# A fused MoE-attention-MoE layer on eight cores: the first store of score maxima moves ahead of later loads, selections and maxima alternate in halves, the roped queries' product moves behind the next block's first product, and GpSimd makes the queries' low parts

## The chip, the cores and the metric

The program runs on the 8 NeuronCores of one Trainium2 chip. Each batch (2) is split over four cores; a core makes the keys and values of its whole batch and the queries of a quarter of the rows (512 of 2048). The metric is the device time, in microseconds, of the slowest core. Engines are named as in the profile: PE (TensorE; PEld is its weight load), DVE (VectorE), ACT (ScalarE), POOL (GpSimd), SP (SyncE, which here only issues DMAs).

## The reference, cut to what matters

```python
def _L0_attn_ref(x, wq, bq, wqc, bqc, wqr, bqr, wkv, bkv, wkr, bkr, wkc, bkc, wv, bv, wo, bo):
    cq = _gelu(x @ wq + bq)                 # x: [2, 2048, 256]; cq, ckv: 64 wide
    q_c = cq @ wqc + bqc
    q_r = x @ wqr + bqr                     # 128 wide, roped
    ckv = _gelu(x @ wkv + bkv)
    k_r = x @ wkr + bkr
    k_c = ckv @ wkc + bkc
    v = (ckv @ wv + bv).reshape(b, s, H, HD).transpose(0, 2, 1, 3)     # 16 heads of 16
    q_r = _apply_rope(q_r, cos, sin)        # x * cos + rotated(x) * sin
    k_r = _apply_rope(k_r, cos, sin)
    q = _gelu(jnp.concatenate([q_c, q_r], axis=-1)).reshape(b, s, H, HD).transpose(0, 2, 1, 3)
    k = _gelu(jnp.concatenate([k_c, k_r], axis=-1)).reshape(b, s, H, HD).transpose(0, 2, 1, 3)
    scores = jnp.einsum('bhqd,bhkd->bhqk', q, k) * scale
    scores = jnp.where(causal[None, None], -jnp.inf, scores)
    attn = jax.nn.softmax(scores, axis=-1)
    out = jnp.einsum('bhqk,bhkd->bhqd', attn, v)
    return out.transpose(0, 2, 1, 3).reshape(b, s, E) @ wo + bo

x = x + 0.5 * _L0_ffn_ref(_layernorm(x), ...)     # 8 experts; those with a gate over 0.5
x = x + _L0_attn_ref(_layernorm(x), ...)
x = x + 0.5 * _L0_ffn_ref(_layernorm(x), ...)
```

## The kernel before, in words

Every engine's program is written out by hand, with semaphores between them; nothing is reordered. The stages in order of time: a router and the experts of the few chosen rows; then the **blocks**, four passes over 512 keys each (PE line 1073 on, DVE from line 1443); then the **stack stage**, the first part of the list `STEPS` that `attention_steps` makes; then scores, exponentials and values, head group after head group; then the output projection and the own rows' experts.

Keys and queries are kept as a high part (rounded) and a low part (what rounding dropped). A 64-row half of the stacked tensors holds, for each head pair, 16 rows of high, 16 of high or low, and 16 of the other, so that one product gives the sum of the three terms; a selection (`select`, lines 1061 and 1062, weights `selects`) copies high and low rows to their places in PSUM, and ACT writes them to `ks` (lines 845 and 887). Heads come in four groups g of four. Groups 0 and 1 are the plain heads (`ks0`, `qs0`), 2 and 3 the roped ones (`ks1`, `qs1`).

The softmax's maximum is found ahead of the scores: for each group and each of four query tiles, PE makes a 128x512 product of `qs` and `ks` (line 1051, "a maximum's product"), and DVE reduces it (line 1437; line 1440 where the causal mask is added). When a group's maxima are complete, DVE folds them (`m_fold`, lines 1489 and 1492), POOL splits them (line 764), PE turns them (`m_turn`, line 1165), DVE copies them to `mrow` (line 1498), and SP stores `mrow` into two rows of `qs` (line 627). The group's scores (line 1178) wait for that store.

In a block PE does, in this order: the first product (`cc`, line 1083), the transposes of the next block (1039), some of the maxima of the tile before, plain keys (1091), values (1095), plain queries (1103), values, maxima, roped keys (1113, into bank 7), maxima, the selections of the plain keys, and then the roped queries (1121), into bank 7 again. For that last one PE waits until DVE has read the roped keys out of bank 7: one `by_cos` and two `by_sin` instructions (lines 1474 and 1478), which multiply by cos and sin. Ahead of those, DVE makes the plain queries from `gel_q` and `high_q` (line 1459, two instructions of 64 partitions): rows 32 to 47 of each half become minus the low part, the others the high part. DVE then reads the roped queries the same way, POOL adds (`gel_r`, line 730), ACT applies gelu and rounds (836, 839), and POOL subtracts for the low parts (741).

The order of the maxima within the blocks is the tuple of three slices in `EARLY`; a bank can be written again when its last reader is done:

```python
early.append((steps[:2 * n], steps[2 * n:3 * n], steps[3 * n:]))
```

In the stack stage, `stack n` makes and copies the eight selections of block n of the roped keys, `stack_q` the eight of the roped queries. SP stands in line for: the values, the queries and all stacked parts; then a branch; then `wo`, `bo` and four loads of `x_own` (lines 615 to 618); then the stores of maxima, group by group.

## Time and profile before

| | |
|---|---|
| time, median of 3 runs | 344.06 us (343.01 to 344.53) |
| the profiled execution | 343.07 us |
| its span on the slowest core | 341.6 us (the eight cores: 337.0 to 341.6) |
| busy in the span | PE 270.1 us (79%), DVE 199.1 (58%), ACT 140.6 (41%), POOL 54.7 (16%) |
| mean granted clock of the cores | 0.897 to 0.908 |

The span is that of the slowest core, from its first to its last instruction; the time outside it is 343.07 - 341.6 = 1.5 us. Granted clock is the share of full speed that TensorE's clock was granted (1.0 is 2.4 GHz, 0.5 is 1.2 GHz). A busy PE is not PE at its peak, since matmuls overlap and their ends are modelled.

### The profile page before, as it was taken

The page shows a single profiled execution, that of the slowest core. Times are in us where ns is not written, and L with a number is a line of the kernel's source. Part 1 is how long each engine was busy: PE and PEld are TensorE (multiplying, and loading weights), DVE is VectorE, ACT ScalarE, POOL GpSimd, SP SyncE. Part 2 cuts the span into 40 slices and gives each one's busy share as a digit, 9 for nine tenths or more (in the row PEclk, how much of TensorE's full clock was granted, in tenths as well). Part 3 has the DMA queues.
Part 4 walks back from the last instruction along what each step waited for, and adds up shares of the span by engine and source line. Part 5 has one row for each costly group of instructions (what it writes and reads, how often), then busy time and mean ns, then how long its engine had stood idle before and what let it go on. Part 6 is the DMA issues. An engine that isn't in the chain of part 4 may idle for free.

```text
span 341.6 us, 4673 instructions; the slowest of 8 cores (337.0 to 341.6 us)
## 1 busy us (share of the span) xinstructions
PE 270.1 (79%) x1671; PEld 173.7 (51%) x1671; DVE 199.1 (58%) x506; ACT 140.6 (41%) x207; POOL 54.7 (16%) x88
## 2 busy tenths in 40 slices
PE   0296159408896969599739999999999899988995
PEld 0232137204563636366426765666567445765673
DVE  1742855600657576867818888888888001227775
ACT  0156200004663634347516455454644577632100
POOL 9710040410132323261000030000000000001000
PEclk9999558955998989969959999999999989989999
DMA  5998640143020100000040000000000000000000
GB/s 157 248 286 198 156 115 0 36 125 124 0 61 3 61 0 0 0 0 2 1 108 3 0 2 3 2 0 5 2 0 2 4 0 2 1 2 1 15 17 31
DMA packets 13211, 15.14 MB, mean 44 GB/s; under 512 B 1926, under 2 KB 10638, under 8 KB 13168
## 3 DMA queue, kind: packets, MB, share of 16 engines
q1 hardware_dynamic: 12800, 14.00, 15.3%
q0 software_dynamic: 384, 0.80, 0.8%
q8 instruction: 15, 0.25, 0.3%
q14 instruction: 12, 0.10, 0.1%
HBM read 11.70 MB, written 3.80 MB: 45 GB/s over the span
## 4 chain that ended last, share of the span: by engine, by line
PE 69%; DVE 13%; DMA 6%; issue 4%; POOL 3%; ACT 3%; SPq 1%; DVEq 0%; POOLq 0%
PE psum L1051 12%; PE psum L1178 11%; PE psum L1194 9%; PE psum L1262 7%; PE psum L974 4%; PE psum L1083 3%; PE psum L959 3%; DMA qs<-mrow 3%; DVE by_sin L1478 2%; DVE qs L1459 2%; PE psum L1095 2%; DMA xs<-xn_d 2%; PE psum L1062 2%; PE psum L1061 2%; PE psum L1181 2%
## 5 line engine op out<-in xcount | busy, mean ns | idle before, releaser
L878 ACT ACTIVATE prob<-psum 128x1024 f32<-128x1024 f32 (+15 forms) x86 | 69.4, 846 | 57.6 <-PE psum L1181 57.4
L1437 DVE TENSOR_REDUCE pmax<-psum 128x1 f32<-128x512 f32 x96 | 61.8, 684 | 21.5 <-PE psum L1051 20.8
L1051 PE MATMUL psum<-ks,qs 128*128 128x512 f32 x160 | 65.5, 471 | 3.3 <-DVE by_sin L1478 0.8
L1178 PE MATMUL psum<-qs,ks 128*128 128x32 f32 (+15 forms) x256 | 53.8, 323 | 8.0 <-DMA qs<-mrow 7.9
L1178 PEld LDWEIGHTS psum<-qs,ks 128*128 128x128 f32 x256 | 44.4, 193 | 19.3 <-DMA qs<-mrow 9.2
L1440 DVE CUSTOM_DVE_ANT_0 unread_max<-psum,mask_q 128x512 f32<-128x512 f32 x64 | 42.5, 687 | 10.8 <-PE psum L1051 10.5
L1194 PE MATMUL psum<-prob,vg 128*17 128x512 f32 (+15 forms) x512 | 38.0, 401 | 0.0
L1051 PEld LDWEIGHTS psum<-ks,qs 128*128 128x128 f32 x160 | 28.1, 195 | 17.6 <-issue 7.8
L1262 PE MATMUL psum<-wet_r,ks 128*128 128x512 f32 x96 | 26.4, 422 | 0.0
L1262 PEld LDWEIGHTS psum<-wet_r,ks 128*128 128x128 f32 x96 | 18.0, 196 | 4.7 <-issue 0.9
L1181 PE MATMUL psum<-mask_right,mask_left 128*128 128x32 bf16 (+1 forms) x172 | 19.5, 192 | 0.0
L1194 PEld LDWEIGHTS psum<-prob,vg 128*17 128x17 f32 x512 | 10.7, 97 | 17.1 <-issue 9.9
L1450 DVE TENSOR_TENSOR vg<-psum,bv_s 128x256 f32<-128x256 f32 x16 | 6.1, 420 | 22.1 <-PE psum L1095 22.1
L940 PE MATMUL psum<-ident,xs 128*128 128x128 f32 x32 | 6.2, 357 | 14.9 <-DVE xs L1280 14.9
L764 POOL TENSOR_TENSOR mhl<-nmax,mhl 128x16 f32<-128x16 f32 x4 | 0.9, 222 | 106.5 <-DVE mhl L1492 106.5
L1039 PE MATMUL psum<-ident,xs 128*128 128x128 f32 x32 | 5.4, 326 | 13.2 <-DMA xs<-xn_d 13.2
L940 PEld LDWEIGHTS psum<-ident,xs 128*128 128x128 f32 x32 | 5.0, 186 | 17.0 <-issue 14.1
L1181 PEld LDWEIGHTS psum<-mask_right,mask_left 128*128 128x128 bf16 x172 | 10.2, 101 | 6.0 <-issue 4.8
L1039 PEld LDWEIGHTS psum<-ident,xs 128*128 128x128 f32 x32 | 4.8, 174 | 15.8 <-issue 15.8
L974 PE MATMUL psum<-wet_r,xh_a 128*128 128x512 f32 x32 | 12.3, 471 | 0.2 <-DVE xl_a L1346 0.2
L845 ACT ACTIVATE ks<-psum,cols_s 128x1024 fp32r<-128x1024 f32 x8 | 8.6, 1111 | 5.4 <-PE psum L1062 5.3
L730 POOL TENSOR_TENSOR gel_r<-by_cos,by_sin 128x640 f32<-128x640 f32 x4 | 6.2, 1539 | 25.7 <-DVE by_sin L1478 25.7
(198 smaller groups left out, 394.2 us busy)
## 6 DMA issues: line engine op xcount, KB each, us to landing
xs<-x_dram SPq DMA_DIRECT2D x4, 512.0 KB, 8.6
wet_s<-wet_dram SPq DMA_DIRECT2D x4, 512.0 KB, 13.4
xn_d<-xs SPq DMA_DIRECT2D x4, 512.0 KB, 9.7
xs<-xn_d SPq DMA_DIRECT2D x4, 512.0 KB, 7.2
cos_s<-cos_t_dram SPq DMA_DIRECT2D x4, 256.0 KB, 3.2
sin_s<-sin_t_dram SPq DMA_DIRECT2D x4, 256.0 KB, 3.8
x_d<-x_dram SPq DMA_DIRECT2D x1, 512.0 KB, 12.7
x_own<-x_d SPq DMA_DIRECT2D x4, 128.0 KB, 4.1
```

Of the source, the lines that this page charges most:

```text
L878: act.activation(prob[:, prob_slot(g, i), 2 * p:2 * p + 2, 0:unit.width], psum[:, 2 * p:2 * p + 2, 0:unit.width], ACT.Exp, scale=SCALE).th ...
L940: last = pe.transpose(psum[:, 2 * (n % 2) + k, t * P:(t + 1) * P], xn_of(TPB * n + t)[:, k * P:(k + 1) * P], ident[:, :])
L959: last = pe.matmul(psum[0:NE, 4 + n % 2, :], wrt_s[:, k, :], xnT_of(n)[:, k, :], start=(k == 0), stop=(k == KT - 1))
L974: last = pe.matmul(psum[:, q % RING, :], x_of(u, x, k), wet_r[:, w, k, c * BLK:(c + 1) * BLK], start=(n == 0), stop=(n == 3 * KT - 1))
L1051: pe.matmul(psum[:, slot.bank, :], qpair(g, h // 2)[:, h % 2, a * P:(a + 1) * P], kpair(g, h // 2)[:, c * BLK:(c + 1) * BLK], start=True, ...
L1083: last = pe.matmul(psum[:, 6, :], wcq_s[:, k, :], rows[:, k, :], start=(k == 0), stop=(k == KT - 1))
L1178: pe.matmul(psum[:, 2 * p + x, at:at + Q - OWN * j], kpair(g, p)[:, j * P:(j + 1) * P], qpair(g, p)[:, x, OWN * j:Q], start=(at == 0), sto ...
L1181: last = pe.matmul(first_columns(psum[:, 2 * p + x, :], unit), mask_left[:, :], mask_right[:, :].unsqueeze(1).to_broadcast([P, len(unit.ti ...
L1194: last = pe.matmul(psum[h * VW:h * VW + VC, 6, OWN * j:Q], vg[:, j, g * HG + h, :], prob[:, prob_slot(g, i), h, at:at + Q - OWN * j], star ...
L1262: last = pe.matmul(psum[:, q % RING_OWN, :], (xh_e, xl_e)[x][:, k, a * P:(a + 1) * P], wet_r[:, w, k, c * BLK:(c + 1) * BLK], start=(n == ...
L1437: dve.reduce_max(best, psum[:, slot.bank, :], AX_X).then_inc(c_read, 1)
L1440: dve.tensor_tensor_reduce(out=unread_max[:, slot.n % 2, :], in0=psum[:, slot.bank, :], in1=mask_q[:, :], scale=1.0, scalar=LOWEST, op0=AL ...
```

## The change

- **SP**: the store of group 0's maxima moves ahead of the wait and the branch in front of `wo`, `bo` and `x_own`. The other three stores stay behind them.
- **PE, blocks**: the product of the roped queries of block n moves behind the first product of block n+1 (after block 3 it stands alone). The maxima in a block move: 2, 0 and 2 at the three places in block 1, 4, 2, 2 in block 2 and 5, 2, 2 in block 3 (before: 2, 1, 1; 4, 2, 2; 6, 3, 3); the middle ones now stand ahead of the plain queries, the last ones ahead of the roped keys. Three of tile 2's go behind the blocks.
- **DVE, blocks**: it reads the roped queries of block n at the head of block n+1, and its reads of maxima and values follow PE's order. The pair at line 1459 is gone.
- **ACT and POOL**: ACT rounds `gel_q` straight into `qs0`, in two instructions of 64 partitions instead of one of 128 into `high_q`. POOL subtracts in place on rows 32 to 47 and 96 to 111 (two instructions of 16 partitions by 512 elements for each block), between its low keys and the low roped parts of the block before. The sign of the low rows turns over in both `qs0` and `selects`.
- **Stack stage**: `stack` and `stack_q` come in halves (four selections and one ACT copy each), with two maxima behind each half of `stack`. `stack_q 0`, three maxima of group 1 and `m_turn 0` come before `stack_q 1` and eight more; before, it was four maxima, all of `stack_q`, `m_turn 0` and eight.

```diff
-SELECTS = ((0, 0, 1.0), (0, 2, -1.0), (1, 1, 1.0), (2, 0, 1.0), (2, 1, 1.0), (3, 2, -1.0))
+PLACED = ((0, 0, 0), (2, 2, 4), (4, 6, 8), (5, 7, 9))
+SELECTS = ((0, 0, 1.0), (0, 2, 1.0), (1, 1, 1.0), (2, 0, 1.0), (2, 1, 1.0), (3, 2, 1.0))
...
-        early.append((steps[:2 * n], steps[2 * n:3 * n], steps[3 * n:]))
-    last = max_steps(0, [QT - 1])
-    order = last[:4]
-    for n in range(NBLK):
-        order += [("stack", n)] + last[4 + 3 * n:7 + 3 * n]
-    order += [("m_fold", 0)]
+        early.append((steps[:PLACED[n][0]], steps[PLACED[n][0]:PLACED[n][1]], steps[PLACED[n][1]:PLACED[n][2]]))
+    last = max_steps(0, [QT - 2])[PLACED[QT - 1][2]:] + max_steps(0, [QT - 1])
+    start = len(last) - 4 * NBLK
+    order = last[:start]
+    for n in range(2 * NBLK):
+        order += [("stack", n)] + last[start + 2 * n:start + 2 * n + 2]
+    order += [("m_fold", 0), ("stack_q", 0)]
...
-    for _ in range(4):
+    for _ in range(3):
         take()
-    order += [("stack_q",), ("m_turn", 0)]
+    order += [("m_turn", 0), ("stack_q", 1)]
...
+            for e in STEPS:
+                if e[0] == "m_turn" and not e[1]:
+                    store_maxima(*e[1:])
...
+            def low_queries(n):
...
+                for x in range(2):
+                    rows = slice(HALF * x + 2 * HD, HALF * x + 3 * HD)
+                    query = qs0[rows, :, x, n * OWN_BLK:(n + 1) * OWN_BLK]
+                    pool.wait_ge(bs["high_q"], 2 * n + x + 1)
...
+                    pool.tensor_tensor(query, gel_q[rows, :, :], query.bitcast(F32), ALU.subtract).then_inc(bs["query"], 1)
+                pool.wait_ge(bs["query"], 2 * n + 2)
...
-                act.copy(high_q[:, :, :], gel_q[:, :, :]).then_inc(bs["high_q"], 1)
+                for x in range(2):
+                    half = slice(HALF * x, HALF * (x + 1))
+                    act.copy(qs0[half, :, x, n * OWN_BLK:(n + 1) * OWN_BLK], gel_q[half, :, :]).then_inc(bs["high_q"], 1)
...
+            def turned_queries(n):
...
+                pe.wait_ge(bs["by"], BY * n + BY // 2)
+                for k in range(KT):
+                    last = pe.matmul(own_view(psum[:, ROT_BANK, 0:OWN_BLK]), wr2_s[:, k, 0, :],
+                                     own_columns((xnT4, xnT_other)[n % 2][:, k, :]), start=(k == 0), stop=(k == KT - 1))
+                last.then_inc(bs["rot_mm"], 1)
...
                 last.then_inc(bs["cc_mm"], 1)
+                if n:
+                    turned_queries(n - 1)
                 if n + 1 < NBLK:
                     turn_block(n + 1)
...
             for n in range(NBLK):
                 first, second, third, _ = EARLY[n]
+                if n:
+                    rope(n - 1, 1)
                 for e in first:
                     maxima(e)
```

PE at the end of block 1 and in block 2, before. The first row is the last of eight selections; 1121 is the roped queries of block 1, 1083 the first product of block 2:

```order
L1062 MATMUL psum<-part,selects 128x512
L1121 MATMUL psum<-xnT_other,wr_s 128x128 x2
L1083 MATMUL psum<-xnT,wcq_s 128x512 x2
L1039 MATMUL psum<-ident,xs 128x128 x8
L1051 MATMUL psum<-ks,qs 128x512 x4
L1091 MATMUL psum<-ccT,wc_s 128x512
L1095 MATMUL psum<-wv_s,ccT 128x256 x2
L1103 MATMUL psum<-ccT,wq_s 128x128 x4
L1095 MATMUL psum<-wv_s,ccT 128x256 x2
L1051 MATMUL psum<-ks,qs 128x512 x2
L1113 MATMUL psum<-xnT,wr_s 128x512 x2
```

The same place in the changed kernel (1085 is the selection, 1114 the first product, 1100 the roped queries of block 1, 1074 a maximum's product):

```order
L1085 MATMUL psum<-part,selects 128x512
L1114 MATMUL psum<-xnT,wcq_s 128x512 x2
L1100 MATMUL psum<-xnT_other,wr_s 128x128 x2
L1062 MATMUL psum<-ident,xs 128x128 x8
L1074 MATMUL psum<-ks,qs 128x512 x4
L1124 MATMUL psum<-ccT,wc_s 128x512
L1128 MATMUL psum<-wv_s,ccT 128x256 x2
L1074 MATMUL psum<-ks,qs 128x512 x2
L1138 MATMUL psum<-ccT,wq_s 128x128 x4
L1128 MATMUL psum<-wv_s,ccT 128x256 x2
L1074 MATMUL psum<-ks,qs 128x512 x2
L1148 MATMUL psum<-xnT,wr_s 128x512 x2
```

The roped queries stand behind the first product instead of ahead of it, and two maxima have moved in between the values and the plain queries.

PE around the turn of group 0's maxima, before (1165 is the turn, 1178 the first scores; `part_q` marks the selections of the roped queries, of which the last two of eight are shown):

```order
L1051 MATMUL psum<-ks,qs 128x512 x7
...
L1061 MATMUL psum<-part_q,selects 128x512
L1062 MATMUL psum<-part_q,selects 128x512
L1165 MATMUL psum<-ident,mhl 8x128 x4
L1051 MATMUL psum<-ks,qs 128x512 x8
L1178 MATMUL psum<-qs,ks 128x512 x2
```

And in the changed kernel (1193 is the turn, 1206 the first scores; of each half of the selections the last ones are shown):

```order
L1074 MATMUL psum<-ks,qs 128x512 x2
...
L1084 MATMUL psum<-part_q,selects 128x512
L1085 MATMUL psum<-part_q,selects 128x512
L1074 MATMUL psum<-ks,qs 128x512 x3
L1193 MATMUL psum<-ident,mhl 8x128 x4
...
L1084 MATMUL psum<-part_q,selects 128x512
L1085 MATMUL psum<-part_q,selects 128x512
L1074 MATMUL psum<-ks,qs 128x512 x8
L1206 MATMUL psum<-qs,ks 128x512 x2
```

The turn now has four of the eight selections and three maxima ahead of it, where it had all eight and four maxima.

SP from the last table load on, before (`qs<-mrow` is the store of maxima, two DMAs for each group):

```order
L589 DMA sin_s<-sin_t_dram 128x512
L549 TENSOR_LOAD count_i
L613 COMPARE_AND_BRANCH
L613 UNCONDITIONAL_BRANCH
L615 DMA wo_s<-wo_dram 128x2x256
L616 DMA bo_s<-bo_dram 128x256
L618 DMA x_own<-x_d 32x4x256 x4
L627 DMA qs<-mrow 2x2x512 x8
L632 DMA out<-x_own 128x256 x4
```

And in the changed kernel:

```order
L590 DMA sin_s<-sin_t_dram 128x512
L613 DMA qs<-mrow 2x2x512 x2
L550 TENSOR_LOAD count_i
L626 COMPARE_AND_BRANCH
L626 UNCONDITIONAL_BRANCH
L628 DMA wo_s<-wo_dram 128x2x256
L629 DMA bo_s<-bo_dram 128x256
L631 DMA x_own<-x_d 32x4x256 x4
L613 DMA qs<-mrow 2x2x512 x6
L640 DMA out<-x_own 128x256 x4
```

The first two of the eight stores have moved ahead of the branch and of the six loads.

## Rows read from the trace of the kernel before

**Rows 1.** Stretches: length; PE, PEld, DVE, ACT, POOL busy (count); granted clock; DMA share; GB/s.

```profile
108.40:112.30 3.90, 3.84 (x10) 2.28 (x11) 1.06 (x4) 0.00 (x0) 1.38 (x1) 0.62 0.07 15
146.10:152.20 6.10, 6.00 (x14) 4.53 (x15) 3.10 (x6) 3.73 (x5) 4.45 (x4) 0.50 0.00 0
160.10:163.20 3.10, 1.85 (x5) 0.86 (x6) 3.03 (x13) 0.48 (x1) 0.22 (x1) 1.00 0.00 0
170.30:176.40 6.10, 0.00 (x0) 0.00 (x0) 0.90 (x4) 0.01 (x1) 0.00 (x0) 0.50 0.62 153
180.00:203.00 23.00, 23.00 (x199) 15.80 (x198) 19.47 (x46) 13.41 (x14) 3.00 (x5) 1.00 0.01 2
```

**Rows 2.** Waits from 92 to 177 us: total us, times, longest.

```profile
PE psum L1121 <- DVE by_sin L1478: 11.6, 4, 3.6
```

**Rows 3.** Timeline of blocks 0 to 2: start, us, engine, instruction, [idle before <-releaser].

```profile
93.60 0.71 PE L1121 MATMUL psum<-xnT,wr_s 128*128 128x128 f32 x4 [1.35 <-DVE by_sin L1478]
94.15 1.88 PE L1083 MATMUL psum<-xnT_other,wcq_s 128*128 128x512 f32 x4
...
101.37 0.62 ACT L867 CAST high_q<-gel_q 128x512 fp32r<-128x512 f32 x1
...
103.04 0.40 PE L1061 MATMUL psum<-part,selects 128*128 128x512 f32 x1
...
103.35 1.30 POOL L741 TENSOR_TENSOR ks<-gel_r,ks 128x512 fp32r<-128x512 f32 x1 [2.41 <-ACT ks L839]
...
103.86 2.20 DVE L1459 SCALAR_TENSOR_TENSOR qs<-gel_q,cols_s,high_q 64x512 fp32r<-64x512 f32 x2
...
104.17 2.12 ACT L845 ACTIVATE ks<-psum,cols_s 128x1024 fp32r<-128x1024 f32 x2 [0.70 <-PE psum L1062]
...
104.67 0.40 PE L1062 MATMUL psum<-part,selects 128*128 128x512 f32 x1
106.09 0.75 DVE L1474 SCALAR_TENSOR_TENSOR by_cos<-psum,br_s,cos_s 128x512 f32<-128x512 f32 x1
106.87 1.53 DVE L1478 SCALAR_TENSOR_TENSOR by_sin<-psum,br_s,sin_s 64x512 f32<-64x512 f32 x2
...
108.46 1.22 PE L1121 MATMUL psum<-xnT_other,wr_s 128*128 128x128 f32 x4 [3.39 <-DVE by_sin L1478]
...
109.47 2.81 PE L1083 MATMUL psum<-xnT,wcq_s 128*128 128x512 f32 x4
```

**Rows 4.** Timeline of the start of the stack stage.

```profile
145.32 0.73 DVE L1478 SCALAR_TENSOR_TENSOR by_sin<-psum,br_s,sin_s 64x128 f32<-64x128 f32 x2
146.09 2.48 DVE L1437 TENSOR_REDUCE pmax<-psum 128x1 f32<-128x512 f32 x4
...
149.44 1.12 ACT L887 ACTIVATE ks<-psum,cols_s 128x1024 fp32r<-128x1024 f32 x1
```

**Rows 5.** Timeline from group 0's fold to its first scores.

```profile
161.98 0.18 DVE L1492 CAST mhl<-nmax 128x16 fp32r<-128x16 f32 x1
...
165.25 3.75 ACT L894 CAST qs<-psum 64x2048 fp32r<-64x2048 f32 x2 [4.67 <-PE psum L1062]
...
165.69 0.68 DVE L1498 CAST mrow<-psum 8x512 fp32r<-8x512 f32 x1 [1.06 <-PE psum L1165]
...
172.46 1.48 SPq L627 DMA_DIRECT2D qs<-mrow  x2
...
176.41 1.22 PE L1178 MATMUL psum<-qs,ks 128*128 128x512 f32 x2 [6.17 <-DMA qs<-mrow]
```

**Rows 6.** Timeline at the later groups' stores (group 1, then group 3).

```profile
203.97 0.67 DVE L1498 CAST mrow<-psum 8x512 fp32r<-8x512 f32 x1
...
207.34 0.73 PE L1178 MATMUL psum<-qs,ks 128*128 128x512 f32 x2 [0.22 <-DMA qs<-mrow]
...
267.08 0.48 PE L1178 MATMUL psum<-qs,ks 128*128 128x256 f32 x2
...
270.62 0.73 PE L1178 MATMUL psum<-qs,ks 128*128 128x512 f32 x2 [1.52 <-DMA qs<-mrow]
```

More of the change, by code:

```diff
@@ L621, in _ @@
             for e in STEPS:
[L622 to L628 removed]
+                if e[0] == "m_turn" and e[1]:
+                    store_maxima(*e[1:])
             for a in range(QT):
@@ L845, in stack_plain @@
                     act.activation(ks0[:, 2 * half:2 * half + 2, n * BLK:(n + 1) * BLK], psum[:, banks[0]:banks[1] + 1, :],
-                                   ACT.Identity, bias=cols_s[:, 5:6]).then_inc(bs["stacked"], 1)
+                                   ACT.Identity, bias=cols_s[:, 4:5]).then_inc(bs["stacked"], 1)
             turned_rows(0)
@@ L1099, in _ @@
                 values_of(1)
+                for e in second:
+                    maxima(e)
                 pe.wait_ge(bs["gel_k"], n + 1)
@@ L1107, in _ @@
                 values_of(3)
-                for e in second:
+                for e in third:
                     maxima(e)
@@ L1114, in _ @@
                 last.then_inc(bs["rot_mm"], 1)
-                for e in third:
-                    maxima(e)
                 stack_plain(stack)
-                pe.wait_ge(bs["by"], BY * n + BY // 2)
-                for k in range(KT):
-                    last = pe.matmul(own_view(psum[:, ROT_BANK, 0:OWN_BLK]), wr2_s[:, k, 0, :], own_columns(rows[:, k, :]),
-                                     start=(k == 0), stop=(k == KT - 1))
-                last.then_inc(bs["rot_mm"], 1)
+            turned_queries(NBLK - 1)
             readers = {"t_turn": (d_att, 1), "t_heads": (d_attT, 1), "t_proj": (d_x2, 1), "t_rows": (fe["high"], 1),
@@ L1442, in maxima, with rope @@
                                              op0=ALU.add, op1=ALU.max, accum_out=best).then_inc(c_read, 1)
+            def rope(n, z):
+                cols = (slice(0, BLK), slice(BLK, KQ))[z]
+                dve.wait_ge(bs["rot_mm"], 2 * n + z + 1)
+                w = cols.stop - cols.start
+                view = own_view if z else lambda ap: ap
+                pick = own_columns if z else lambda ap: ap
+                b = br2_s[:, 1 - z:2 - z]
+                dve.scalar_tensor_tensor(out=view(by_cos[:, cols]), in0=view(psum[:, ROT_BANK, 0:w]), scalar=b,
+                                         in1=pick(cos_s[:, n % 2, :]), op0=ALU.add, op1=ALU.mult).then_inc(bs["by"], 1)
+                for d0, s0 in ((0, HALF), (HALF, 0)):
+                    src = slice(s0, s0 + HALF)
+                    dve.scalar_tensor_tensor(out=view(by_sin[d0:d0 + HALF, cols]), in0=view(psum[src, ROT_BANK, 0:w]),
+                                             scalar=br2_s[src, 1 - z:2 - z], in1=pick(sin_s[src, n % 2, :]),
+                                             op0=ALU.add, op1=ALU.mult).then_inc(bs["by"], 1)
@@ L1444, in _, with values_of @@
+            def values_of(n, half):
+                for t in range(2 * half, 2 * half + 2):
+                    dve.wait_ge(bs["v_mm"], TPB * n + 2 * half + 2)
+                    dve.tensor_tensor(vg[:, TPB * n + t, :, 0:HD],
+                                      psum[:, half, (t % 2) * E:(t % 2 + 1) * E].rearrange("p (h w) -> p h w", h=H),
+                                      bv_s[:, :].rearrange("p (h w) -> p h w", h=H), ALU.add).then_inc(bs["v"], 1)
             for n in range(NBLK):
@@ L1453, in _ @@
-                for e in (*second, *third):
-                    maxima(e)
-                dve.wait_ge(bs["high_q"], n + 1)
-                for x in range(2):
-                    half = slice(HALF * x, HALF * (x + 1))
-                    dve.scalar_tensor_tensor(out=qs0[half, :, x, n * OWN_BLK:(n + 1) * OWN_BLK], in0=gel_q[half, :, :],
-                                             scalar=cols_s[half, 4:5], in1=high_q[half, :, :].bitcast(F32),
-                                             op0=ALU.mult, op1=ALU.add).then_inc(bs["query"], 1)
@@ L1462, in _ @@
-                if n == NBLK - 1:
-                    dve.memset(psum[:, 6, :], 0.0).then_inc(s_vpad, 1)
+                values_of(n, 0)
+                for e in second:
+                    maxima(e)
+                values_of(n, 1)
+                for e in third:
+                    maxima(e)
                 dve.wait_ge(bs["table"], 32 * n + 32)
                 after(dve, bs["added"], n)
-                for z, cols in enumerate((slice(0, BLK), slice(BLK, KQ))):
-                    dve.wait_ge(bs["rot_mm"], 2 * n + z + 1)
-                    w = cols.stop - cols.start
-                    view = own_view if z else lambda ap: ap
-                    pick = own_columns if z else lambda ap: ap
-                    b = br2_s[:, 1 - z:2 - z]
-                    dve.scalar_tensor_tensor(out=view(by_cos[:, cols]), in0=view(psum[:, ROT_BANK, 0:w]), scalar=b,
-                                             in1=pick(cos_s[:, n % 2, :]), op0=ALU.add, op1=ALU.mult).then_inc(bs["by"], 1)
-                    for d0, s0 in ((0, HALF), (HALF, 0)):
-                        src = slice(s0, s0 + HALF)
-                        dve.scalar_tensor_tensor(out=view(by_sin[d0:d0 + HALF, cols]), in0=view(psum[src, ROT_BANK, 0:w]),
-                                                 scalar=br2_s[src, 1 - z:2 - z], in1=pick(sin_s[src, n % 2, :]),
-                                                 op0=ALU.add, op1=ALU.mult).then_inc(bs["by"], 1)
@@ L1482, in _ @@
+                rope(n, 0)
+            rope(NBLK - 1, 1)
+            dve.wait_ge(bs["gel_q"], G * NBLK)
+            dve.memset(psum[:, 6, :], 0.0).then_inc(s_vpad, 1)
             for e in STEPS:
```

76 lines of the change are left out of this document (36 added, 40 removed).

## The prediction

> **What bounds the kernel now.** I read the stretches first. Between 180 and 203 us, in the scores and values, PE is busy 23.00 of 23.00 us at a granted clock of 1.00 [rows 1]: that stage is bound by PE, so whatever brings the first scores forward moves the end by as much. They start at 176.41 [rows 5]. Ahead of them PE loses time in three ways. First, four waits for DVE's `by_sin`, 11.6 us in all [rows 2]. Second, a clock at half speed after such waits: 0.62 on average from 108.4 to 112.3 and 0.50 from 146.1 to 152.2 [rows 1]. Third, 6.1 us without a matmul just before the first scores, while the DMA engines are 62% busy [rows 1]; the wait is put down to the store of `mrow` [rows 5].
>
> Block 1 shows how the first comes about. The last of eight selections starts at 104.67 and the first at 103.04, so they follow each other every 0.23 us, and PE could go on at 104.9. Its next instruction, the roped queries, starts at 108.46, when the second `by_sin` has ended (106.87 + 1.53 = 108.40). DVE had begun that triple only at 106.09, since the pair at line 1459 held it from 103.86 on [rows 3].
>
> **The change, part by part.**
>
> *Roped queries behind the next first product, and the pair off DVE.* Without the pair the triple can start at 103.86 and, at the length it has (106.09 to 108.40, 2.31 us), ends at 106.2. PE now has the first product between: 104.9 + 1.88 = 106.8 [rows 3]. The wait is gone with 0.6 us to spare. The same holds in blocks 0 and 2, where the pattern repeats. Behind block 3 stands no first product: there the triple (2.31) runs beside eight selections (8 x 0.23 = 1.85), and about 0.5 us of waiting stays. Gain: 11.6 - 0.5 = 11.1 us.
>
> *The clock behind those waits.* At full clock the roped queries take 0.71 us and the first product 1.88; behind the waits of blocks 1 and 2 they take 1.22 and 2.81 (109.47; block 2 repeats it) [rows 3], 0.51 + 0.93 = 1.44 more. Without those waits the cause that these rows show is gone. Gain: 2 x 1.44 = 2.9 us.
>
> *The clock at the start of the stack stage.* From 146.1 to 152.2, after the fourth wait, 14 matmuls take 6.0 us at a granted 0.50 [rows 1]; at 0.23 each they would take 3.2. This hangs on how the clock takes the shorter waits that remain. Bounds: 0 and 2.8 us. I take 2.8, since from 160.1 to 163.2 PE is busy only 1.85 of 3.10 us and the grant is still 1.00 [rows 1].
>
> *Halves in the stack stage.* The number of selections is the same (eight for each block, 0.23 each), so only the chain behind the blocks counts. From the end of DVE's roped queries (145.32 + 0.73 = 146.05) to the end of ACT's first copy of the stage (149.44 + 1.12 = 150.56) pass 4.5 us [rows 4]. The third half writes the banks which that copy reads. Until then PE now has one maximum, two halves of four selections and four maxima, 13 x 0.23 = 3.0 us. New wait: 1.5 us. Afterwards a half and its two maxima take PE 6 x 0.23 = 1.4 us, DVE 2 x 0.62 = 1.24 (2.48 for four reads) and ACT 1.12 [rows 4], so PE sets the pace, and the sum of work is what it was. Loss: 1.5 us.
>
> *Turn ahead of the second half, and store ahead of the loads.* Before, from the end of the fold (161.98 + 0.18 = 162.16) to the first scores (176.41) pass 14.25 us: PE does all eight selections before the turn, `mrow` is copied until 166.37, ACT copies the queries until 169.0, SP waits for that, issues six loads and gives the store at 172.46 [rows 5]. After it, DVE does three reads (1.86), `mrow` (0.68) and five reads (3.1) until the bank of PE's eighth maximum is free; with that product (0.23) and some 0.2 of latency the scores can start 6.1 us behind the fold. The store is hidden under this: in group 1 the scores start 207.34 - (203.97 + 0.67) = 2.7 us after `mrow` [rows 6], so here at 1.86 + 0.68 + 2.7 = 5.2. So are ACT's last two copies: the turn waits for one read (0.62), it and four selections take about 1.5, and half of 3.75 [rows 5] is 1.9, together 4.0. Gain: 14.25 - 6.1 = 8.1 us. If the cover of the reads were gone, 5.2 would be left as the next limit. The six loads now collide with nothing that waits: their 6 us of traffic fall into the first scores, which move no data by DMA until group 1's store.
>
> *What moves behind the first scores.* Eleven maxima of group 1 are done by then instead of twelve: 0.23 us more on a full PE. By the planned order the turn of group 3 moves behind a pair of score products of 0.48 us, at the one later store where PE waits noticeably (1.52 us) [rows 6]. Loss: 0.7 us.
>
> *What costs nothing, and what hides it.* ACT's two half-height copies: a 128 x 512 copy takes 0.62 us [rows 3]; its length follows the 512 elements, so I take 0.62 more a block (bounds 0 and 0.7). ACT waits 0.70 us for PE before its copies of the stack [rows 3], which covers it; without the cover it would be 0.62 a block. POOL's two instructions: no row shows 16 partitions, the nearest, 128 x 512, takes 1.30 [rows 3], so 2.6 a pair. They can start when ACT has rounded, at 101.99 in block 1, and the first maximum that needs them follows the last selection, the first product and the roped queries: 104.9 + 1.88 + 0.71 = 107.5, without counting transposes. That is 5.5 us for 2.6. The roped low parts behind them on POOL come 2.6 us later, and none is needed before the stack stage; only the last block's counts there, and it stands behind no such pair.
>
> The Trainium skill speaks against this move: GPSIMD Engine Reference, section "Engine selection", sends elementwise work to VectorE, because GpSimd is about twice as slow with two inputs. Twice the pair's 2.20 us on DVE [rows 3] would be 4.4 us, an estimate by that page. By the row the queries are ready 2.9 us early and by the page 1.1 us early; the sum would be the same by both.
>
> **The sum.** 11.1 + 2.9 + 2.8 - 1.5 + 8.1 - 0.7 = 22.7 us off the profiled execution's 343.07 (span 341.6 and 1.5 around it): 320.4. I round to 320 because the three maxima that leave block 3 also take reads from DVE where PE waited for it, which I have not counted. The median of the runs shown, 344.06, is 1.0 us above the profiled execution, within what a measurement leaves open; changes under 0.5%, 1.7 us, cannot be told from none.
>
> **Rivals.**
>
> *The clock does not hold (0.18).* In the stack stage PE works in groups of 1.4 us, with small waits for banks between. If the clock falls there as it did behind the long waits, the grant is 0.50 and a matmul takes 0.43 us (6.0 / 14) instead of 0.23. With the same 14 slow ones as before only the 2.8 us are lost: 323.2. With all 32 selections and 16 maxima slow, 34 more at 0.2 add 6.8: 330. For it speaks the stretch at 0.50; against it the 1.00 from 160.1 to 163.2 [rows 1]. The Trainium skill has this as a rule: TensorE: Matmul & The Clock Gate, section "A second HAM failure mode: psum-queue depth-cycling", tells of a kernel whose short idle times between product groups, from cycling through PSUM banks, made the clock fall and recover again and again.
>
> *The rope wait comes back (0.12).* The spare is 0.6 us, about one read of 0.62 [rows 3, 4]. If DVE is still at its maxima when the roped keys are ready, which the new places allow since the last ones stand right ahead, every read more is a wait. If half of the 11.1 comes back, the time is 326.
>
> *The store is not what held the scores (0.05).* If something else that SP or ACT does last keeps 6 us before the scores, the time is 326.4. Against it: in groups 1 and 3 PE waits 0.22 and 1.52 us for the same store [rows 6].
>
> *Slower (0.03).* POOL's instructions on 16 partitions take far longer than 1.30 us, and the queries' maxima wait at four places (three blocks and the stack stage). To pass 344.8 they must give back 24.4 us, 6.1 a place on top of the 5.5 spare: 11.6 us a pair, 5.8 an instruction. Nothing shows above 1.30 at this length, so this is the least likely.
>
> **How the numbers follow.** The forecast has 0.62. Its own ends: without the new wait of 1.5 and with full clock at the first scores (1.22 us for two products there against 0.73 for group 1's [rows 5, 6], over the first few some 1.6), 317.3; with two or three us of small waits, 323. The range goes from 316.5 to 327: it takes in the clock rival's milder half and the half returned wait, and leaves out the rest. All but the last rival are faster by over 0.5%: faster 0.96, within 0.5% 0.01, slower 0.03.
>
> **What would show it.** Right: no wait for `by_sin` at the roped queries of blocks 0 to 2 and about 0.5 us behind block 3; first product near 1.9 us in every block; the granted clock 0.9 or more up to the fold; first scores near 153 to 154 us, released by a maximum's read or by the store within 1 us; behind them some 165 us as before. Wrong: a row of 2 us or more for PE waiting on POOL's queries, on DVE's triple or on ACT's stacked parts; a stretch at 0.50 in the stack stage; or first scores after 158 us.

## The result and the profile after

The changed kernel takes 315.44 us (median of 4 runs, 314.52 to 316.25) against 343.53 us for the kernel before beside it: a ratio of 0.918, 95% interval 0.914 to 0.922. The direction was forecast; the time lies 1.06 us below the low end of the range, 316.5, and 4.6 us below the predicted 320.0. The profiled execution took 315.78 us, with a span of 314.3 on its slowest core (the eight: 311.0 to 314.3). The span fell by 27.3 us. The starts in the timelines of the two slowest cores split that by stretch:

| stretch | before | after | gain | predicted |
|---|---|---|---|---|
| up to the first selection of block 0 | 89.82 | 89.46 | 0.36 | 0 |
| from there to the last roped queries (blocks) | 54.37 | 38.82 | 15.55 | 11.1 + 2.9 = 14.0 |
| to the end of the fold (stack stage) | 17.97 | 16.61 | 1.36 | 2.8 - 1.5 = 1.3 |
| to the first scores | 14.25 | 6.09 | 8.16 | 8.1 |
| to the end | 165.19 | 163.32 | 1.87 | -0.7 |

PE's six longest waits in the changed kernel between the first selections and the own experts (total us, times, longest):

```profile
PE psum L1206 <- DMA qs<-mrow: 2.0, 2, 1.8
PE psum L1074 <- DVE pmax L1465: 1.1, 1, 1.1
PE psum L1193 <- DVE pmax L1468: 0.9, 1, 0.9
PE psum L1074 <- DVE by_sin L1484: 0.8, 1, 0.8
PE psum L1100 <- DVE by_sin L1484: 0.5, 1, 0.5
PE psum L1084 <- ACT ks L910: 0.4, 1, 0.4
```

Against [rows 2], the four waits of 11.6 us for `by_sin` at the roped queries have become one of 0.5, behind block 3. New is 1.1 us for a maximum's read in block 3; the new wait for ACT is 0.4 us. The 0.8 us behind block 3 stood there before (0.83), and the 0.9 us is the read that the turn waits for. From the selections of block 1 to the first maxima of block 2, and four rows of block 3, in the timeline (start, us, engine, instruction):

```profile
100.09 2.71 POOL L755 TENSOR_TENSOR qs<-gel_q,qs 16x512 fp32r<-16x512 f32 x2 [1.12 <-ACT qs L891]
...
102.15 1.53 DVE L1484 SCALAR_TENSOR_TENSOR by_sin<-psum,br_s,sin_s 64x512 f32<-64x512 f32 x2
...
102.88 1.27 POOL L762 TENSOR_TENSOR ks<-gel_r,ks 128x512 fp32r<-128x512 f32 x1
102.92 1.88 PE L1114 MATMUL psum<-xnT,wcq_s 128*128 128x512 f32 x4
...
104.64 0.61 PE L1100 MATMUL psum<-xnT_other,wr_s 128*128 128x128 f32 x4
105.08 1.04 PE L1062 MATMUL psum<-ident,xs 128*128 128x128 f32 x8
...
105.87 1.16 PE L1074 MATMUL psum<-ks,qs 128*128 128x512 f32 x4
...
114.85 1.88 PE L1114 MATMUL psum<-xnT_other,wcq_s 128*128 128x512 f32 x4
...
116.93 1.17 PE L1074 MATMUL psum<-ks,qs 128*128 128x512 f32 x4
119.19 0.47 PE L1074 MATMUL psum<-ks,qs 128*128 128x512 f32 x1 [1.09 <-DVE pmax L1465]
...
128.28 0.71 PE L1100 MATMUL psum<-xnT_other,wr_s 128*128 128x128 f32 x4 [0.45 <-DVE by_sin L1484]
```

The second `by_sin` ends at 102.15 + 1.53 = 103.68, a microsecond before the roped queries at 104.64, and the first product takes 1.88 us where it took 2.81 [rows 3]. POOL's pair ends at 102.80; PE reached the first maximum that needs it at 105.87. The rows of blocks 2 and 3 before that go with these:

```profile
112.12 1.04 PE L1039 MATMUL psum<-ident,xs 128*128 128x128 f32 x8
...
125.52 1.22 PE L1121 MATMUL psum<-xnT,wr_s 128*128 128x128 f32 x4 [3.22 <-DVE by_sin L1478]
126.53 2.81 PE L1083 MATMUL psum<-xnT_other,wcq_s 128*128 128x512 f32 x4
128.78 1.49 PE L1051 MATMUL psum<-ks,qs 128*128 128x512 f32 x4
```

From the fold to the first scores, and group 1's first scores:

```profile
144.72 0.17 DVE L1525 CAST mhl<-nmax 128x16 fp32r<-128x16 f32 x1
...
146.67 0.67 DVE L1531 CAST mrow<-psum 8x512 fp32r<-8x512 f32 x1
...
147.37 1.48 SPq L613 DMA_DIRECT2D qs<-mrow  x2
...
150.04 1.11 PE L1074 MATMUL psum<-ks,qs 128*128 128x512 f32 x2
150.98 0.63 PE L1206 MATMUL psum<-qs,ks 128*128 128x512 f32 x2
...
180.43 0.73 PE L1206 MATMUL psum<-qs,ks 128*128 128x512 f32 x2 [0.17 <-DMA qs<-mrow]
```

The store is given right behind `mrow`, and the scores follow a maximum's product without a wait. They run at full speed: two products in 0.63 us, against 1.22 in [rows 5]. The clock by stretch (length; busy of PE, PEld, DVE, ACT, POOL; granted clock; DMA share; GB/s), after:

```profile
93.60:108.40 14.80, 14.80 (x72) 10.60 (x72) 10.37 (x26) 11.16 (x18) 8.61 (x7) 1.00 0.17 47
108.40:128.00 19.60, 18.34 (x77) 12.43 (x75) 16.68 (x36) 13.81 (x27) 11.46 (x10) 1.00 0.05 19
128.28:144.89 16.61, 15.15 (x62) 11.11 (x62) 14.25 (x35) 11.85 (x13) 7.72 (x7) 1.00 0.00 1
144.89:150.98 6.09, 4.54 (x16) 2.57 (x17) 5.96 (x16) 4.54 (x5) 0.22 (x1) 1.00 0.01 3
151.00:154.60 3.60, 3.60 (x22) 2.65 (x21) 3.60 (x9) 2.74 (x3) 0.00 (x0) 1.00 0.84 195
```

and the first 3.6 us of scores before:

```profile
176.40:180.00 3.60, 3.59 (x12) 2.31 (x13) 1.29 (x2) 1.30 (x2) 0.00 (x0) 0.56 0.00 0
```

Nothing is left of the 0.62 and 0.50 in [rows 1]. In the first 3.6 us of scores PE does 22 matmuls (of mixed widths) instead of 12, although the six loads, moved behind the store, keep the DMA engines 84% busy there.

### The profile page after: what moved, and what is told of

Its sections match the earlier page's. It is cut to its first block, busy times and chain, and to the rows that moved or that the text cites. A ratio compares the mean times of both kernels' runs of the same rounds, so it can differ in the third digit from the quotient of the medians.

```text
span 314.3 us, 4694 instructions; the slowest of 8 cores (311.0 to 314.3 us)
## 1 busy us (share of the span) xinstructions
PE 258.9 (82%) x1671; PEld 168.9 (54%) x1671; DVE 192.3 (61%) x498; ACT 143.4 (46%) x213; POOL 64.4 (20%) x96
## 4 chain that ended last, share of the span: by engine, by line
PE 73%; DVE 10%; DMA 6%; issue 4%; POOL 4%; ACT 2%; SPq 0%; POOLq 0%; DVEq 0%; ACTq 0%
PE psum L1074 12%; PE psum L1206 12%; PE psum L1222 10%; PE psum L1290 7%; PE psum L997 4%; PE psum L982 3%; PE psum L1114 3%; PE psum L1128 2%; PE psum L1148 2%; PE psum L1084 2%; PE psum L1085 2%; DMA qs<-mrow 2%; DMA xs<-xn_d 2%; PE psum L1209 2%; PE psum L1062 2%
## 5 line engine op out<-in xcount | busy, mean ns | idle before, releaser
L1074 PE MATMUL psum<-ks,qs 128*128 128x512 f32 x160 | 61.8, 448 | 2.8 <-DVE pmax L1465 1.1
L1206 PE MATMUL psum<-qs,ks 128*128 128x32 f32 (+15 forms) x256 | 52.3, 317 | 2.2 <-DMA qs<-mrow 2.0
L1074 PEld LDWEIGHTS psum<-ks,qs 128*128 128x128 f32 x160 | 27.1, 189 | 14.4 <-issue 7.1
L1290 PE MATMUL psum<-wet_r,ks 128*128 128x512 f32 x96 | 25.2, 407 | 0.0
L1290 PEld LDWEIGHTS psum<-wet_r,ks 128*128 128x128 f32 x96 | 17.3, 189 | 4.5 <-issue 0.9
L683 POOL TENSOR_TENSOR rstd<-mean_var,eps_s 128x4 f32<-128x4 f32 (+1 forms) x8 | 1.8, 226 | 48.8 <-DVE mean_var L1561 45.7
L755 POOL TENSOR_TENSOR qs<-gel_q,qs 16x512 fp32r<-16x512 f32 x8 | 10.3, 1282 | 5.9 <-ACT qs L891 5.3
```

Of the source, the lines that this page charges most:

```text
L755: pool.tensor_tensor(query, gel_q[rows, :, :], query.bitcast(F32), ALU.subtract).then_inc(bs["query"], 1)
L1074: pe.matmul(psum[:, slot.bank, :], qpair(g, h // 2)[:, h % 2, a * P:(a + 1) * P], kpair(g, h // 2)[:, c * BLK:(c + 1) * BLK], start=True, ...
L1206: pe.matmul(psum[:, 2 * p + x, at:at + Q - OWN * j], kpair(g, p)[:, j * P:(j + 1) * P], qpair(g, p)[:, x, OWN * j:Q], start=(at == 0), sto ...
L1290: last = pe.matmul(psum[:, q % RING_OWN, :], (xh_e, xl_e)[x][:, k, a * P:(a + 1) * P], wet_r[:, w, k, c * BLK:(c + 1) * BLK], start=(n == ...
```

## Experiments

The first eight undo one part of the change or do one part alone, and the last four vary what lies behind it. Since the slowest core also carries differences between cores from before the blocks (the first selection starts between 86.3 and 89.9 us there), this table gives the median over the eight cores of each stretch, from the starts in every core's timeline: blocks (first selection to last roped queries), stack stage and turn (to the first scores), scores and values (to the last score product), rest (to the end). Times are medians of the timed runs; a ratio under the table is to the kernel before, timed beside that run.

| kernel | time | blocks | stack, turn | scores | rest |
|---|---|---|---|---|---|
| before | 343.53 | 54.85 | 32.21 | 124.47 | 40.38 |
| after | 315.44 | 38.83 | 22.70 | 123.93 | 39.94 |
| store late | 322.21 | 38.83 | 28.40 | 125.08 | 39.24 |
| store alone | 335.71 | 54.60 | 25.88 | 124.36 | 40.72 |
| rope ahead | 318.38 | 40.64 | 22.70 | 123.88 | 40.53 |
| rope alone | 335.40 | 47.43 | 33.60 | 124.38 | 39.89 |
| pair on DVE | 322.06 | 43.47 | 23.08 | 123.18 | 39.17 |
| pair off DVE alone | 332.18 | 45.24 | 32.33 | 124.46 | 39.85 |
| old counts | 318.81 | 39.77 | 24.02 | 123.79 | 40.57 |
| whole stacks | 318.19 | 38.83 | 24.76 | 123.76 | 39.84 |
| turn only | 313.58 | 38.83 | 22.68 | 121.01 | 39.19 |
| improved | 312.68 | 37.99 | 22.70 | 121.00 | 39.33 |
| improved, turn earlier still | 315.40 | 37.99 | 22.68 | 123.03 | 39.14 |

**Store late.** The changed kernel with group 0's store back behind the loads.

```diff
-            for e in STEPS:
-                if e[0] == "m_turn" and not e[1]:
-                    store_maxima(*e[1:])
...
-                if e[0] == "m_turn" and e[1]:
+                if e[0] == "m_turn":
```

> The changed kernel with only group 0's store put back behind the branch and the six loads. Theory (the queue on SP held the first scores): in the changed kernel ACT's last copy ends at 149.3; branch 0.6, six loads 2.8 and the landing of the store, 3.9 us after its issue before, bring the scores from 151.0 to 156.7, 5.7 us; and since PE then stands still before them, the clock falls and the first group costs some 1.5 us more. So about 322.6 us, ratio to the kernel before 0.939. Rival 1 (the store was not what held the scores): within 1 us of the changed kernel, 315.4. Rival 2 (the slow clock at the first scores was not due to the gap): 321.1, with 1.00 granted behind the gap.

322.21 us, 0.940 of before (0.937 to 0.944): the theory's time within 0.4. The wait is back, and the low clock with it. One row of its timeline, and the stretch behind it:

```profile
156.22 1.22 PE L1201 MATMUL psum<-qs,ks 128*128 128x512 f32 x2 [6.03 <-DMA qs<-mrow]
```

```profile
156.20:159.80 3.60, 3.58 (x11) 2.35 (x12) 1.30 (x3) 1.29 (x2) 0.00 (x0) 0.50 0.00 0
```

The stretch to the first scores grows by 5.7 us, and what follows by another 1.0 (median over the cores of scores and rest together, 164.28 against 163.33). So the early store also buys clock behind the first scores. The part next to them shows more: from the first scores to group 1's pass 31.9 us (median over the cores) where the changed kernel takes 29.5. Against that, seven of the eight cores have none of the later dips of the clock (see "After again").

**Store alone.** The kernel before with the first loop of the diff above, and nothing else of the change.

> The kernel before with only group 0's store moved ahead of the branch and the loads. Theory: the store lands 2.7 us behind mrow (166.4), at 169.1; PE ends its eight maxima and ACT its copies before 170.5, so the scores start 5.9 us earlier, and without the empty stretch the first group runs at full clock, 1.5 us more: 343.5 - 7.4 = 336.1, ratio 0.978. Rival 1 (clock not tied to that gap): 337.6. Rival 2 (the store was not what held them): 343.5.

335.71 us, 0.979 (0.976 to 0.982): near the theory's 336.1, but not by its terms, so the time is in part luck. Here the turn still stands behind all eight selections, and the first scores come at a low clock even without a wait for the store: the row is

```profile
169.80:173.00 3.20, 3.20 (x13) 1.96 (x12) 2.46 (x6) 1.46 (x3) 0.00 (x0) 0.58 0.57 149
```

On seven of the eight cores it is so; on core 0 those products run at full clock. The stretch to the first scores is 6.3 us shorter, where the theory had 5.9, but most of the 1.5 us of clock behind them did not come: from the first scores to group 1's pass 30.6 us on the seven cores, 29.5 on core 0, and 30.9 to 31.9 before. So the wait for the store is not all that brings the low clock there. In the changed kernel, which has the shorter turn too, all eight cores take 29.4 to 29.5; no run has the shorter turn of this stage alone.

**Rope ahead.** The changed kernel with the roped queries back at the end of their own block; the pair stays on POOL.

```diff
-                if n:
-                    turned_queries(n - 1)
...
-            turned_queries(NBLK - 1)
+                turned_queries(n)
...
-                if n:
-                    rope(n - 1, 1)
...
-            rope(NBLK - 1, 1)
+                rope(n, 1)
```

> The changed kernel with the roped queries' product (and DVE's reads of it) put back to the end of its own block; the rest, the pair on POOL too, stays. Theory A (the pair on DVE made most of the waits): each of blocks 0 to 2 gets the wait that block 3 still has, 0.45 us, in all 1.4 us, and no slow clock: 317. By the prediction's own step, with the triple at 103.86 of block 1, the wait would be 1.3 us a block: 319.3. Rival (the product's new place is what removed the waits): most of 14 us come back, 326 to 329.

318.38 us, 0.928 (0.925 to 0.931), between the theory's two numbers. There are four waits again, but small ones, and the product behind them keeps its 1.88 us:

```profile
PE psum L1100 <- DVE by_sin L1482: 2.4, 4, 0.7
```

```profile
104.75 0.71 PE L1100 MATMUL psum<-xnT_other,wr_s 128*128 128x128 f32 x4 [0.66 <-DVE by_sin L1482]
105.30 1.88 PE L1114 MATMUL psum<-xnT,wcq_s 128*128 128x512 f32 x4
```

The blocks lose 1.81 us; the other 1.1 or so lies behind the first scores (below). With the pair gone from DVE, the move of the roped queries has little left to do.

**Rope alone.** The kernel before with only that move (`turned_queries` and `rope` as in the change).

> The kernel before with one part of the change: the roped queries stand behind the next block's first product; the pair stays whole on DVE, the store behind the loads. Theory (each wait of some 3.5 us shrinks by the product it now stands behind, about 2 us in each of three blocks, and the clock holds somewhat longer): about 8 less, 335.3. Rival (the whole of the waits and their clock go): 14 less, 329.3.

335.40 us, 0.979 (0.976 to 0.982), as the theory said. Block 0's wait is gone and those of blocks 1 and 2 are halved (1.68 and 1.52 us), but behind block 3 there is no product to stand behind, and the wait stays whole:

```profile
136.24 0.71 PE L1077 MATMUL psum<-xnT_other,wr_s 128*128 128x128 f32 x4 [3.64 <-DVE by_sin L1461]
138.25 1.49 PE L1051 MATMUL psum<-ks,qs 128*128 128x512 f32 x2 [0.83 <-DVE by_sin L1461]
```

The two maxima behind it take 1.49 us, as they do at that place in the kernel before.

**Pair on DVE.** The changed kernel with the pair back on DVE, ahead of the roped keys; ACT's single rounding copy and the old signs come back with it.

```diff
-                low_queries(n)
...
+                dve.wait_ge(bs["high_q"], n + 1)
+                for x in range(2):
+                    half = slice(HALF * x, HALF * (x + 1))
+                    dve.scalar_tensor_tensor(out=qs0[half, :, x, n * OWN_BLK:(n + 1) * OWN_BLK], in0=gel_q[half, :, :],
+                                             scalar=cols_s[half, 5:6], in1=high_q[half, :, :].bitcast(F32),
+                                             op0=ALU.mult, op1=ALU.add).then_inc(bs["query"], 1)
```

> The changed kernel with the plain queries' pair back on DVE ahead of its reads of the roped keys (ACT's one rounding copy instead of two, nothing on POOL). Theory (both parts are needed; the spare behind the first product is 0.6 to 1 us): the triple is 1.5 to 2.2 us later, so a wait of 0.8 to 1.5 us in blocks 0 to 2 and 1.5 more behind block 3, 4 to 6 us in all: 320.4. Rival 1 (the product's new place alone hides DVE's work): 315.4. Rival 2 (nothing hides it): the four pairs' 6.9 us come back in full, 322.3, with slow clocks 325.

322.06 us, 0.939 (0.935 to 0.943): 1.7 above the theory, and just below the times of the last rival. The waits sum to what the theory had, 4.5 us, but in three places, the longest (2.5) behind block 3; there the clock falls on seven of the eight cores, which the theory did not have. On the slowest core:

```profile
PE psum L1098 <- DVE by_sin L1482: 4.5, 3, 2.5
```

```profile
130.57:136.00 5.43, 4.98 (x13) 3.72 (x14) 3.44 (x9) 1.36 (x3) 1.55 (x1) 0.50 0.00 0
```

**Pair off DVE alone.** The kernel before with POOL's `low_queries`, the two ACT copies and the turned signs, and no pair on DVE.

> The kernel before with one part of the change: the low halves of the query pair are made on POOL and leave DVE; roped queries still stand at the end of their own block, the store behind the loads. Theory (the pair stands ahead of the sines that the roped queries wait for, 2.6 us a block, so that the four waits of 11.6 us fall to about 2 us): 343.1 - 9.8 = 333.5. Between: a gain of 6.9 only, 336. Rival (POOL's pair holds DVE up by as much): 343.

332.18 us, 0.969 (0.966 to 0.972): 10.7 us gained, where the theory had 9.8. Of the 11.6 us of waits 5.3 stay (0.62, 1.15, 1.49 and 2.00 in the four blocks), more than the 2 us expected, yet the blocks are 9.6 us shorter, since no product behind the first three is slow. This is the largest single part.

**Old counts.** The changed kernel with the numbers of maxima of the kernel before.

```diff
-PLACED = ((0, 0, 0), (2, 2, 4), (4, 6, 8), (5, 7, 9))
+PLACED = ((0, 0, 0), (2, 3, 4), (4, 6, 8), (6, 9, 12))
```

> The changed kernel with the maxima placed as in the kernel before: fewer of them inside the blocks, more at the beginning of the stack stage. Theory (the maxima that leave block 3 were the part of the blocks' gain that the prediction did not count, and in the stack stage each costs a wait): 316.9, i.e. 1.5 slower than the changed kernel. Rival (maxima cost the same in either place): 315.4.

318.81 us, 0.930 (0.928 to 0.932): the theory's sign, more than twice its size. The three maxima cost the blocks 0.94 us; the wait of 1.1 us for a read in block 3 stands here too. At the start of the stack stage they had kept PE busy; without them it waits for ACT, and on six of eight cores the clock falls behind that wait:

```profile
135.00 0.80 PE L1084 MATMUL psum<-ks,selects 128*128 128x512 f32 x1 [2.40 <-ACT ks L910]
135.60 0.63 PE L1085 MATMUL psum<-ks,selects 128*128 128x512 f32 x1
```

Those six take 24.0 to 24.2 us from the blocks to the first scores, the other two 22.7, as the changed kernel does, although their wait for ACT is 2.40 us too.

**Whole stacks.** The changed kernel without the fine alternation.

```diff
-    for n in range(2 * NBLK):
-        order += [("stack", n)] + last[start + 2 * n:start + 2 * n + 2]
+    for n in range(NBLK):
+        order += [("stack", 2 * n), ("stack", 2 * n + 1)] + last[start + 4 * n:start + 4 * n + 4]
```

> The changed kernel with both halves of a stack made together and then four maxima, in place of the fine alternation. Theory (the alternation saves the low clock at the start of the stack stage and gives back a wait; the prediction's +2.8 and -1.5): 316.6. Rival (without it TensorE waits for whole stacks and loses the clock for the stage): 321 or more.

318.19 us, 0.928 (0.926 to 0.931). The loss of 2.9 us against the changed kernel is real, but its cause is not the theory's: the clock holds without the alternation. Its stack stage, and one of four waits alike:

```profile
127.74:152.27 24.53, 20.15 (x79) 13.25 (x78) 19.94 (x50) 15.82 (x17) 7.68 (x8) 1.00 0.01 1
```

```profile
137.03 0.47 PE L1074 MATMUL psum<-ks,qs 128*128 128x512 f32 x1 [0.42 <-DVE pmax L1465]
```

With four maxima in a row, PE waits for a bank each time (1.67 us in all); the stretch to the first scores is 2.06 us longer, and the rest of the 2.9 us lies outside it, where the dips vary.

**After again.** The changed kernel unaltered.

> The changed kernel unaltered, as the control of the runs beside it. 315.4 us by the runs so far. If the dip of the clock at the start of the own experts (six products in 2.78 to 2.85 us instead of 1.67) falls on a core by chance, the slowest core and the cores with the dip change from one execution to the next.

315.29 us, 0.920 (0.918 to 0.922). Behind the first scores the cores differ in two places. In the first profile of the changed kernel, core 3 and core 0 at group 3's first scores:

```profile
244.30 1.22 PE L1206 MATMUL psum<-qs,ks 128*128 128x512 f32 x2 [1.81 <-DMA qs<-mrow]
...
245.53 1.91 PE L1222 MATMUL psum<-prob,vg 128*17 128x288 f32 x16
```

```profile
243.67 0.73 PE L1206 MATMUL psum<-qs,ks 128*128 128x512 f32 x2 [1.82 <-DMA qs<-mrow]
...
244.39 1.06 PE L1222 MATMUL psum<-prob,vg 128*17 128x288 f32 x16
```

and the same two cores at the first product of the own experts:

```profile
276.47 1.67 PE L1290 MATMUL psum<-wet_r,ks 128*128 128x512 f32 x6
```

```profile
274.46 2.93 PE L1290 MATMUL psum<-wet_r,ks 128*128 128x512 f32 x6
```

Behind the same wait one core falls to the low clock and the other doesn't, and the second falls later instead. Each such dip is worth 1.2 to 1.6 us: scores and values take 122.6 us on two cores and 123.8 to 124.1 on six, the rest 39.1 to 39.2 on four and 40.6 to 40.8 on four. Before, core 1 has a dip at the first scores, one at group 3 and one at the own experts. In this second profile the dips lie on other cores (the rest takes 40.6 or more on cores 0, 1 and 2), so which core has them is not the kernel's doing. Of the sixteen cores of the two profiles three have both dips, one has neither, and the others have one.

**Improved, and turn only.** Two edits to the changed kernel: one maximum of block 3 moves from its first place to its second, and the planner puts the later groups' turns 1.5 us earlier. The second run has the turn's edit alone.

```diff
-PLACED = ((0, 0, 0), (2, 2, 4), (4, 6, 8), (5, 7, 9))
+PLACED = ((0, 0, 0), (2, 2, 4), (4, 6, 8), (4, 7, 9))
...
-            turns.append((clock["dve"] + 1.5, ("m_turn", step[1])))
+            turns.append((clock["dve"], ("m_turn", step[1])))
```

> The changed kernel with two edits: the maxima that leave block 3 placed at its fourth, seventh and ninth step (instead of as now), so that the last one is not waited for behind the block, and the turn of the attention groups started without its surcharge of 1.5. Theory (waits that the trace after shows, 0.4 to 1.1 us each at the end of block 3, are on the path): 313.9. Rival (they stand beside other waits): 315.4.

> The changed kernel with one of the two edits of the run named improved: the later groups' turns come some two product pairs earlier; the maxima leave block 3 as in the changed kernel. The two edits together took 315.29 to 312.68, and by its stages 0.84 us of that lay in the blocks. Theory (the wait for group 3's queries, 1.8 us, and the dip of the clock that some cores show behind it are the rest): blocks 38.83 us as in the changed kernel, scores and values 121.0 us instead of 122.6 or 124.1, total 313.5. Rival (the turn's place is worth nothing by itself, the gain behind the first scores was luck of the dips): scores and values 122.6 to 124.1, total 315.3.

312.68 us, 0.911 (0.907 to 0.914), and 313.58 us, 0.914 (0.912 to 0.917): the first lies 1.2 below its theory and beats both kernels, by 0.8% against the changed one beside it; the second comes within 0.1 of its theory. The move of the maximum takes 0.84 us from the blocks (the 1.1 us wait in block 3 is gone). The turn takes scores and values from 122.6 or 124 to 121.0 us on every core but one in turn only: the wait for group 3's queries halves, the small ones of groups 1 and 2 are gone, and no dip follows. The one core, at 122.4, falls to the low clock at the first scores. From turn only:

```profile
243.35 0.73 PE L1206 MATMUL psum<-qs,ks 128*128 128x512 f32 x2 [0.89 <-DMA qs<-mrow]
...
244.07 1.06 PE L1222 MATMUL psum<-prob,vg 128*17 128x288 f32 x16
```

**Turn earlier still.** As improved, with `clock["dve"] - 1.0`.

> As the run named improved, with the turns planned another 1.0 us earlier, which puts group 3's five products and those of groups 1 and 2 three to four places further ahead. Theory (the 0.9 us that PE still waits for group 3's queries goes with it): scores and values 120.1 us, total 311.8. Rival (the turn then waits for the fold or for the copy of mrow instead, or each turn takes as much as it gives): 312.7 or more.

315.40 us, 0.919 (0.916 to 0.922): the rival. The wait for the store is gone, and larger ones stand in its place, 2.8 us in three places, since the turn now comes ahead of POOL's split of the fold:

```profile
PE psum L1193 <- POOL mhl L786: 2.8, 3, 1.1
```

## Why the prediction missed

**What failed: the low clock at the first scores, put at nothing in the sum.** The term "What moves behind the first scores" was a loss of 0.7 us; the slowest cores gained 1.87 there, and the median over all cores 1.6. The starts of the groups' first scores split the 1.87 (core 1 before, core 3 after; us):

| stretch | before | after | gain |
|---|---|---|---|
| first scores to group 1's | 30.93 | 29.45 | 1.48 |
| group 1's to group 3's | 63.28 | 63.87 | -0.59 |
| group 3's to the end | 70.98 | 70.00 | 0.98 |

The two losses that the term counted fall in the second row (31 maxima instead of 30 ahead of group 3's scores, and the later turn) and held, 0.59 for 0.7. The first row is the clock: PE does the same 246 matmuls in it, before and after. The prediction named it only among its own ends, at 1.6 us, and left it out of the sum: it priced the low clock behind the waits in the blocks, and not behind the 6.1 us wait that it removed itself. The gain is there on every core (30.9 to 31.9 us before, 29.4 to 29.5 after), and store late, with the wait back, takes 30.9 to 32.1 again. Store alone shows that the wait is not the only cause; which part of the shorter turn holds the clock there stays open. The third row is luck: both cores have a dip at group 3, but core 1 before has one at the own experts too and core 3 after has none. Without that luck the time would lie at the low end of the range, some 315.44 + 0.98 = 316.4 us, an estimate from this row. Two of the prediction's own signs missed with this step and the next: the first scores came at 150.98, not at 153 to 154, and the end 163.3 us behind them, not 165.

**Too small as well: the blocks.** They gained 15.55 us where 14.0 stood. The waits account for 11.6 - 0.45 = 11.15, so 4.4 is left for the 2.9 of the clock. The clock term held: from the roped queries to what follows the first product block 2 took 112.12 - 108.46 = 3.66 us before and 105.08 - 102.92 = 2.16 after, block 3 took 128.78 - 125.52 = 3.26 and 116.93 - 114.85 = 2.08, together 2.7 us less. The other 1.7 us has no term in the sum. The three maxima that the prediction left uncounted are worth 0.94 by old counts. Against them stands the new wait of 1.09 us for a read: rope alone has it too (1.08) and rope ahead has 0.18, so it came with the move of the roped queries.

The new places of the maxima, with DVE's reads in that order, had no term either, and they matter. By the medians of the blocks, pair off DVE alone gains 9.61 us, from there to rope ahead 4.60, and from there to the changed kernel 1.81; the other way round, rope alone gains 7.42, from there to pair on DVE 3.96, and from there 4.64. The middle steps are the numbers and places of the maxima. Less the 0.94 for the numbers, the places are worth 3.0 to 3.7 us there. So part of the waits that the prediction gave to its two moves went with the places. No run changes the places alone, and how much of the missing 1.7 us is theirs stays open.

**The stack stage: sum right, terms not.** 1.36 us against 1.3. The low clock went, as said, but the wait for ACT came as 0.42, not 1.5. That would leave 2.8 - 0.42 = 2.4; what took the other 1.0 no run splits. The three maxima that came in from block 3 did not: in old counts, without them, the stage takes 16.6 us too on the two cores at full clock, because PE then waits 2.40 us for ACT. So that part of the agreement is luck. By whole stacks the clock does not come from the alternation; rope alone shows the low clock there still, behind the wait of 3.64 us, and so does pair on DVE on seven cores, behind 2.5.

**Right.** 0.5 us of waiting behind block 3 (0.45); the first product at 1.88 us in every block; the turn and the store (8.16 for 8.1); behind the six loads no wait shows. The spare behind `by_sin` held (0.96 us for 0.6), so that rival did not come.

**The rules that were weighed.** POOL's pair took 2.71 us on 16 partitions, the 2.6 that the row of 128 x 512 gave. By the Trainium skill, GPSIMD Engine Reference, section "Engine selection", about twice DVE's time would have been some 4.4 us, an estimate. The trace shows 2.71 against DVE's 2.20 [rows 3], a factor of 1.2 (POOL on two times 16 partitions, DVE on two times 64, both with 512 elements). That the pair leaves DVE all the same pays 6.6 us (pair on DVE, against the changed kernel), because DVE was waited for and POOL was not. The clock rival did not come in the changed kernel: the granted clock was 1.00 from 93.6 to 154.6. With the old counts the clock did fall there, on six of eight cores, behind the wait of 2.40 us. The rule beside it (the Trainium skill, TensorE: Matmul & The Clock Gate, section "A second HAM failure mode: psum-queue depth-cycling") tells of short idle times between product groups that make the clock fall again and again. Whole stacks, with its waits of 0.42 us for banks, does not bear it out: the clock stayed at 1.00.

## What to carry to other kernels

When a wait is removed, price the low clock behind it at every place where the trace shows one, with the rows of that place, and put it into the sum and not only into the range. Undo the parts one by one: the store, the pair and the roped queries alone give 7.4, 10.7 and 7.5 us, but taken out of the whole they cost 6.8, 6.6 and 2.9, so what a part is worth depends on which others are there. Give every move in the program a run of its own, the places of the small pieces of work too: here those were worth 3.0 to 3.7 us of the blocks, and none of the runs took them alone. A planner's place for a step is worth trying on both sides: the turn 1.5 us earlier gave 1.7 us, and 1.0 us further on took 2.7 back.

## What was not expected of the hardware

POOL's subtraction takes as long on 16 partitions as on 128 (2.71 us for two of 512 elements, against 1.27 for one of 128 x 512). Behind the same wait of 1.8 us for the store some cores fell to half clock and others stayed at full speed; behind 0.9 us, in turn only, none shows the dip. A core can differ from itself, too: core 3 has the dip at group 3 in one profile of the changed kernel and not in the other. No run shows what decides it.
